# Whole fp32 products instead of partly split ones in a cross-network recommender kernel

**Profiler page.** One profiled execution on the slowest core, in us unless ns is written; L12 is line 12 of the kernel. 1 busy time (PEld: TensorE's weight loads), 2 busy tenths in 40 slices (PEclk: granted clock), 3 DMA queues, 4 the chain that ended last, 5 costly groups with the idle time before them and its releaser, 6 DMA issues.

```text
span 1780.5 us, 16823 instructions
## 1 busy us (share of the span) xinstructions
PE 1506.3 (85%) x4784; PEld 873.7 (49%) x4784; DVE 1445.8 (81%) x922; ACT 498.1 (28%) x596; POOL 1327.6 (75%) x643
## 2 busy tenths in 40 slices
PE   0369598997979889797997979799797988979998
PEld 0135354554545545454553545455454554545555
DVE  1377698796979969697996969889696996969995
ACT  0122132232323323232332323223232332323322
POOL 7778788797978979797897978879797897940000
PEclk9979799898989989898998989999898998989998
DMA  3759477674657757476774647776465775646730
GB/s 88 162 130 207 105 170 169 151 163 110 161 141 169 168 134 169 104 160 146 179 168 109 164 105 162 169 167 156 111 160 130 169 168 136 160 110 157 169 83 1
DMA packets 112746, 255.46 MB, mean 143 GB/s; under 512 B 23674, under 2 KB 54266, under 8 KB 112724
## 3 DMA queue, kind: packets, MB, share of 16 engines
q1 hardware_dynamic: 92244, 249.72, 58.5%
q0 software_dynamic: 20448, 5.45, 3.2%
q10 hardware_dynamic: 32, 0.01, 0.0%
HBM read 236.47 MB, written 18.62 MB: 143 GB/s over the span
## 4 chain that ended last, share of the span: by engine, by line
POOL 71%; issue 11%; PE 11%; DMA 4%; POOLq 0%; ACT 0%; DVE 0%
POOL emb L372 71%; PE acc L700 10%; DMA emb<-in_tbl,ids_now 2%; DMA ids_now<-in_ids 2%; PE ps_m L739 0%; PE ps_m L729 0%; DVE feat_a L596 0%; PE ps_m L725 0%; PE ps_m L747 0%; ACT cur L414 0%; POOLq L126 0%; POOLq L386 0%; PE ps_t L673 0%; ACT hid L435 0%; POOLq L378 0%
## 5 line engine op out<-in xcount | busy, mean ns | idle before, releaser
L372 POOL DMA_INDIRECT emb<-in_tbl,ids_now x624 | 1318.8, 2114 | 222.9 <-issue 187.3
L700 PE MATMUL acc<-prod,w_sb 128*128 128x512 f32 (+1 forms) x2112 | 992.4, 609 | 20.5 <-DVE prod L528 13.7
L528 DVE TENSOR_TENSOR prod<-tile_x,tile_h 128x2048 f32<-128x2048 f32 (+1 forms) x384 | 729.2, 1925 | 13.6 <-PE acc L700 11.1
L700 PEld LDWEIGHTS acc<-prod,w_sb 128*128 128x128 f32 (+1 forms) x2112 | 404.8, 194 | 410.3 <-issue 379.3
L465 ACT ACTIVATE high<-prod 128x1024 fp32r<-128x1024 f32 (+1 forms) x336 | 355.5, 1058 | 830.6 <-DVE prod L528 677.7
L538 DVE TENSOR_TENSOR low<-prod,high 128x1024 fp32r<-128x1024 f32 (+1 forms) x336 | 409.3, 1218 | 194.8 <-ACT high L465 193.9
L700 PE MATMUL acc<-high,w_high 128*128 128x512 f32 (+1 forms) x672 | 343.1, 592 | 0.0
L528 DVE TENSOR_TENSOR prod<-shift_x 117x1024 f32<-117x1024 f32 (+1 forms) x127 | 247.9, 1971 | 92.9 <-DMA shift_x<-x_dram 63.1
L673 PE MATMUL ps_t<-ident_sb,emb 128*128 128x128 f32 (+1 forms) x80 | 22.2, 433 | 243.0 <-DMA emb<-in_tbl,ids_now 243.0
L700 PE MATMUL acc<-high,w_low 128*128 128x512 f32 (+1 forms) x672 | 212.4, 398 | 0.0
L700 PE MATMUL acc<-low,w_high 128*128 128x512 f32 (+1 forms) x672 | 209.3, 393 | 3.2 <-DVE low L538 3.2
(11 more groups left out here) (26 smaller groups left out, 208.3 us busy)
## 6 DMA issues: line engine op xcount, KB each, us to landing
tile_x<-x_dram SPq DMA_DIRECT2D x160, 512.0 KB, 7.9
shift_x<-x_dram SPq DMA_DIRECT2D x465, 156.0 KB
tile_h<-h_dram SPq DMA_DIRECT2D x128, 512.0 KB, 11.9
emb<-in_tbl,ids_now POOLq DMA_INDIRECT x624, 2.3
h_dram<-next_h SPq DMA_DIRECT2D x32, 256.0 KB, 4.1
x_dram<-emb_t SPq DMA_DIRECT2D x30, 256.0 KB
tile_x<-x_dram SPq DMA_DIRECT2D x15, 156.0 KB
x_dram<-emb_t SPq DMA_DIRECT2D x32, 56.0 KB
```

Source lines behind the costliest of these rows:

```text
L372: nc.gpsimd.indirect_dma_start(out=emb[:, f * DIM:(f + 1) * DIM], out_offset=None, in_=tables[f], in_offset=bass.IndirectOffsetOnAxis(ap=i ...
L528: nc.vector.tensor_tensor(prod[0:rows, slot:slot + many, :], a, b, ALU.mult).then_inc(made, many)
L700: last = nc.tensor.matmul(acc[:, cols], stationary, moving[:, cols], start=(c == 0), stop=(c == COUNT[phase[0]] - 1))
```

**Timings so far.**

| what | kernel before |
|---|---|
| times of three runs | 1785.84, 1784.99, 1781.28 us |
| span of the profiled execution | 1780.5 us |
| TensorE products busy | 1506.3 us (85%) |
| VectorE busy | 1445.8 us (81%): multiplications 729.2 + 247.9, subtractions 409.3 |
| ScalarE busy | 498.1 us (28%), of it 355.5 rounding |
| GpSimd busy | 1327.6 us (75%), of it 1318.8 in 624 gathers |
| chain of waits that ended last | GpSimd gathers 71%, TensorE products 10%, issue 11% |
| VectorE, two tiles in one multiplication / one tile / one subtraction | 2.28 / 1.21 / 1.22 us |
| weight loads in a run of whole tiles (four to a tile) | 0.19 us busy, 0.24 us idle before each |
| shortest gather; idle before the next one of a block | 0.94 us; 0.30 us |
| transposition of block 2; of the last block | at 210.8 us; at 1583.0 us |
| granted TensorE clock, mean | 0.933 |

**Reference program.**

```python
e = jnp.stack([tbl_0[ids[:, 0]], ..., tbl_38[ids[:, 38]]], axis=1)      # (2048, 39, 16)
z0 = jnp.einsum('bid,bjd->bdij', e, e).reshape(B, D, 39 * 39)
cur0 = relu(jnp.einsum('bdk,kl->bld', z0, W0))                          # L = 128
next_h, direct0 = jnp.split(cur0, 2, axis=1)
z1 = jnp.einsum('bid,bjd->bdij', e, next_h).reshape(B, D, 39 * 64)
cur1 = relu(jnp.einsum('bdk,kl->bld', z1, W1))
z = jnp.sum(jnp.concatenate([direct0, cur1], axis=1), axis=-1)          # (2048, 192)
h = relu(jnp.concatenate([z, dense_ctx], axis=1) @ W_top1 + b_top1)
h = relu(h @ W_top2 + b_top2)
y = h @ W_top3
```

**Modification.** No tile is split any more. Every product tile goes through TensorE as a whole fp32 product; the roundings on ScalarE, the subtractions on VectorE, the split weights, their buffers and their semaphores are gone, and all 20 weight tiles of layer 1 lie in one buffer. `GROUP` goes from 2 to 1, so each VectorE multiplication makes one tile. The diff, cut to its core:

```diff
-SPLIT = [[1, 3, 4], [2, 7, 9, 12, 14, 16, 18], [2, 4, 7, 9, 12, 14, 16, 18]]
-EITHER = sorted(set(SPLIT[L1_EVEN] + SPLIT[L1_ODD]))
-WHOLE = [c for c in range(N1) if c not in SPLIT[L1_EVEN] or c not in SPLIT[L1_ODD]]
-HIGHS, LOWS = 3, 3
-LAG = 2
-GROUP = 2
-AHEAD = 5
+GROUP = 1
...
-            def round_high(phase, b, rows=PART, only=None):
...
-                    nc.scalar.activation(high[0:rows, (part + i) % HIGHS, :],
-                                         prod[0:rows, (slot + c) % RING, :],
-                                         ACT.Copy).then_inc(high_made, 1)
...
-            def subtract(phase, b, i, c, newest, rows):
...
-                nc.vector.tensor_tensor(low[0:rows, (part + i) % LOWS, :],
-                                        prod[0:rows, (slot + c) % RING, :],
-                                        high[0:rows, (part + i) % HIGHS, :].bitcast(fp32),
-                                        ALU.subtract).then_inc(low_made, 1)
...
-            for weights, w_high, _ in split_weights:
-                nc.vector.tensor_copy(w_high, weights).then_inc(weights_high, 1)
...
-                    if c in SPLIT[phase[0]]:
...
-                        passes = [(w_high[:, w, :], there), (w_low[:, w, :], there),
-                                  (w_high[:, w, :], low[0:rows, (part + i) % LOWS])]
-                    else:
-                        pe.wait_ge(made, n + c + 1)
-                        passes = [(whole(c), here)]
...
+                    pe.wait_ge(made, n + c + 1)
+                    for half in range(COLS // BANK):
+                        cols = slice(half * BANK, (half + 1) * BANK)
+                        last = nc.tensor.matmul(acc[:, cols], w[:, c, :], prod[0:rows, (slot + c) % RING, cols],
+                                                start=(c == 0), stop=(c == COUNT[phase[0]] - 1))
                     last.then_inc(used, 1)
```

More of the change, by code:

```diff
@@ L65, with phases @@
 NEXT_X = 7
-def phases(layers, n, k):
+def phases(layers, n):
     out = []
     for layer in layers:
[L72 to L82, removed]
-def begins(phase, b):
[L87 to L95, removed]
-    else:
[L97 to L100, removed]
+        out.append((layer, n))
+        n += COUNT[layer]
+    return out, n
+PROLOGUE, N_FIRST = phases([L0, L0], 0)
+BLOCK, n_end = phases([L1_EVEN, L0, L1_ODD, L0], N_FIRST)
+N_BLOCK = n_end - N_FIRST
+LAST = phases([L1_EVEN, L1_ODD], N_FIRST)[0]
+assert N_BLOCK % RING == 0
+def begins(phase, b):
+    _, n = phase
+    return n + N_BLOCK * b, n % RING
 def groups(pairs, slot, most):
@@ L119, with cin_kernel @@
 KB = HALF + CTX
-def cin_kernel(nc, ids, tables, ctx_t, w0a, w0b, w1, w1s, b1, b2, wt1a, wt1b, wt2, wt3, ident, out):
-    fp32, fp32r, u32 = mybir.dt.float32, mybir.dt.float32r, mybir.dt.uint32
+def cin_kernel(nc, ids, tables, ctx_t, w0a, w0b, w1, b1, b2, wt1a, wt1b, wt2, wt3, ident, out):
+    fp32, u32 = mybir.dt.float32, mybir.dt.uint32
     ALU, ACT, AX = mybir.AluOpType, mybir.ActivationFunctionType, mybir.AxisListType
@@ L147, in cin_kernel @@
         prod = sb("prod", [PART, RING, COLS])
-        high = sb("high", [PART, HIGHS, COLS], fp32r)
-        low = sb("low", [PART, LOWS, COLS], fp32r)
         direct = sb("direct", [PART, COLS])
@@ L156, in cin_kernel @@
         w0_sb = sb("w0_sb", [K0, N0, CH])
[L157 to L161, removed]
+        w1_sb = sb("w1_sb", [PART, N1, CH])
         feat_a = sb("feat_a", [PART, PART])
@@ L176, in cin_kernel @@
         w0b_sb = prod[0:K0, 0, 0:N0 * CH].rearrange("p (c l) -> p c l", c=N0)
-        w1s_sb = prod[:, 1:3, :].rearrange("p a (c l) -> p (a c) l", l=CH)[:, 0:len(EITHER), :]
         acc0 = ps("acc0", [PART, COLS])
@@ L206, in cin_kernel @@
         used = sem("used")
-        high_made = sem("high_made")
-        low_made = sem("low_made")
-        w1_in = sem("w1_in")
         context_in = sem("context_in")
-        weights_high = sem("weights_high")
-        weights_low = sem("weights_low")
         next_h_ready = sem("next_h_ready")
@@ L300, in _ @@
             sp.dma_start(w0b_sb, w0b).then_inc(w0_in, 16)
-            sp.dma_start(w1s_sb, w1s).then_inc(w1_in, 16)
             sp.dma_start(w1_sb[:, :, :], w1).then_inc(weights_in, 16)
@@ L453, in score @@
                 act.dma_start(out[:, bass.ds(b * PART, PART)], y_now[:, :]).then_inc(y_stored, 16)
-            def round_high(phase, b, rows=PART, only=None):
[L457 to L464, removed]
-                    nc.scalar.activation(high[0:rows, (part + i) % HIGHS, :],
-                                         prod[0:rows, (slot + c) % RING, :],
-                                         ACT.Copy).then_inc(high_made, 1)
-            early = range(AHEAD)
             evacuate_first()
-            round_high(PROLOGUE[0], 0, K0)
-            round_high(PROLOGUE[1], 0, K0, range(2))
             relu0(0, 0, N0, True)
-            round_high(PROLOGUE[1], 0, K0, range(2, N0))
             act.wait_ge(weights_in, 16 * 8)
@@ L478, in body @@
                 even, odd = (BLOCK[0], BLOCK[2]) if more_h else LAST
-                round_high(even, b, only=early)
                 relu0(b, 1, begins(even, b)[0], first)
                 if mlp:
-                    round_high(even, b, only=range(AHEAD, JOIN_DIRECT - 1))
                     hidden1(b - 1)
                 else:
-                    round_high(even, b, only=range(AHEAD, NEXT_X + AHEAD + 1))
                     evacuate(1)
-                    round_high(even, b, only=range(NEXT_X + AHEAD + 1, JOIN_DIRECT - 1))
                 move_dsum(b)
-                round_high(even, b, only=range(JOIN_DIRECT - 1, N1))
-                if more_h:
-                    round_high(BLOCK[1], b, K0)
                 relu1(b, 0, begins(even, b)[0] + N1, first)
-                round_high(odd, b, only=early)
                 if more_h:
                     relu0(b + 1, 0, begins(odd, b)[0])
-                round_high(odd, b, only=range(AHEAD, MLP2 + AHEAD + 1))
                 if mlp:
                     hidden2(b - 1)
-                round_high(odd, b, only=range(MLP2 + AHEAD + 1, NEW_X + AHEAD + 1))
                 if more_x:
                     evacuate(b + 2)
-                round_high(odd, b, only=range(NEW_X + AHEAD + 1, N1))
-                if more_h:
-                    round_high(BLOCK[3], b, K0)
                 relu1(b, 1, begins(odd, b)[0] + N1, first)
@@ L529, in multiply @@
                                         ALU.mult).then_inc(made, many)
-            def subtract(phase, b, i, c, newest, rows):
[L533 to L537, removed]
-                nc.vector.tensor_tensor(low[0:rows, (part + i) % LOWS, :],
-                                        prod[0:rows, (slot + c) % RING, :],
-                                        high[0:rows, (part + i) % HIGHS, :].bitcast(fp32),
-                                        ALU.subtract).then_inc(low_made, 1)
             def layer(phase, b, pairs, operands, rows, before={}, behind={}, most=GROUP):
-                n, k, slot, part = begins(phase, b)
-                made_here, waiting = 0, list(enumerate(SPLIT[phase[0]]))
+                n, slot = begins(phase, b)
+                made_here = 0
                 for group in groups(pairs, slot, most):
@@ L553, in layer @@
                     made_here += len(group)
-                    while waiting and (made_here > waiting[0][1] + LAG or made_here == len(pairs)):
-                        i, c = waiting.pop(0)
-                        subtract(phase, b, i, c, made_here - 1, rows)
                     for c in group:
@@ L678, in transpose, with layer @@
                     last.then_inc(transposed, 1)
-            def layer(phase, b, acc, whole, w_high, w_low, split, rows, behind={}):
-                n, k, slot, part = begins(phase, b)
+            def layer(phase, b, acc, w, rows, behind={}):
+                n, slot = begins(phase, b)
                 for c in range(COUNT[phase[0]]):
-                    here = prod[0:rows, (slot + c) % RING]
-                    if c in SPLIT[phase[0]]:
-                        i, w = SPLIT[phase[0]].index(c), split.index(c)
-                        there = high[0:rows, (part + i) % HIGHS]
-                        pe.wait_ge(high_made, k + i + 1)
-                        passes = [(w_high[:, w, :], there), (w_low[:, w, :], there),
-                                  (w_high[:, w, :], low[0:rows, (part + i) % LOWS])]
-                    else:
-                        pe.wait_ge(made, n + c + 1)
-                        passes = [(whole(c), here)]
-                    for j, (stationary, moving) in enumerate(passes):
-                        if j == 2:
-                            pe.wait_ge(low_made, k + i + 1)
-                        for half in range(COLS // BANK):
-                            cols = slice(half * BANK, (half + 1) * BANK)
-                            last = nc.tensor.matmul(acc[:, cols], stationary, moving[:, cols],
```

(14 more changed lines are left out.)

**Outcome.** New time over old: 0.9368, so faster.

The kernel took 1671.44 us, the median of four runs (1669.33 to 1673.61), against 1784.49 us before: a ratio of 0.9368 with a 95% interval of 0.9354 to 0.9381, or 113 us less. The prediction was 1688 us.

The account below looks back on a forecast made before the run. The prediction took gathers to bound the kernel before and TensorE, at 98.4 us a block, after. Start, 13 blocks and tail summed as 1785 - 15 - 93 + 11 = 1688 us, range 1660 to 1735.

Parts of the forecast that it names:

- the gathers and not TensorE set the pace before: Steady-state blocks before: 105.8 us from one 20 us gather to the next, TensorE idle 12.33 us; chain of waits 71% gathers.
- whole tiles cost TensorE 7.1 us a block: TensorE: 21 of a block's 54 tiles go from split to whole, 0.34 us more each, giving 98.4 us a block.
- one gather passes per step of TensorE: After the change, TensorE paces VectorE's multiplications at one per 1.72 us, and one gather is expected per such step.
- the gathers of a block would need 91 us: Gathers in a block after: 38 x 1.72 + 20.3 + 5 of landing and ids = 91 us, under TensorE's 98.4.
- the 13 blocks: Steady-state blocks: 98.4 us each instead of 105.6, for -93 us.
- The 98.4: TensorE's time per block after: 90.0 us without a wait, 1.3 for the transposition, 7.1 for whole tiles.
- The start: Up to the transposition at 210.8 us: about 15 us earlier, as two gathers were waited for there.
- the tail: The end, already bound by TensorE: 41 split tiles cost +14 us, less 3 of slow clock, +11 in the sum.
- The other side: The change making the kernel slower, chance 0.05; a milder case had 2.0 us a gather, 101 us a block, about 1722 us.
- the strongest rival: Back-to-back single multiplications catch each gather twice: 2.42 us a gather, 117 us a block, 1930 us; no separate chance given.

**Why the prediction was right.**

**The main cause.** In the kernel before, the gathers on GpSimd set the pace at 105.5 us a block, because VectorE ran through long stretches without a pause beside them; after the change VectorE pauses behind most operations, a block's gathers are through in time, and TensorE sets the pace at 97.7 us. The number that shows it: one more pause of 0.21 us a block on VectorE, with all its work and all the split tiles kept, took the kernel before from 1785 to 1647 us, as the gather that had lasted 20.0 us was then through in 2.2. And with only 20 of the 39 gathers in a block, the kernel before took 1553 us, 90.6 us a block.

**That the gathers and not TensorE set the pace before: right.** It was read from TensorE's idle 12.33 us before a transposition and from a stretch in which a block without that wait took 90.0 us. With the subtractions alone left out, the block took 90.8 us.

**That whole tiles cost TensorE 7.1 us a block, 0.34 us for each of 21 tiles: right.** The block went from 90.8 us (without subtractions) to 97.7 (after), 6.9 us. Over the kernel, going from split tiles without subtractions to whole tiles, both with pairs, cost 104 us. So the three parts of the change are -211 us for the subtractions, +104 for the whole tiles and -7 for single multiplications; the change pays only because the first is larger.

**That one gather passes per step of TensorE, one tile in 1.72 us: right,** in the stretches where TensorE paces VectorE: gathers of 1.41 us and 0.30 between them.

**That the gathers of a block would need 91 us, 38 steps of 1.72 us, one long gather with its pause at 20.3 and 5 for landing and ids: one term wrong.** The prediction took the 20 us gather for a fixed cost. It is a gather kept waiting, by 13 VectorE operations that follow each other without a pause; after the change none lasts over 2.0 us, and GpSimd waits some 24 us a block for the transposition (291.5 us in twelve waits). The step had no effect on the time, since TensorE's part was longer either way.

**The size: 17 us too high.** The term mis-sized is the one for the 13 blocks, forecast at -93 us (98.4 against 105.6 us a block) and measured at -101 (97.7 against 105.5). The 98.4 held 1.3 us for a transposition at a granted clock of 0.50 behind its wait; with the wait gone it took 0.71. The start, up to the transposition of block 2, came out at -18 us instead of -15, the tail, from the last transposition on, at +10 against +11. These parts come to -109 between the two profiled spans, where the forecast had -97; the medians are 113 us apart, which makes up nearly all the rest of the 17.

**The other side was underrated.** The prediction named as the strongest rival that single multiplications run back to back catch each gather twice, 1930 us, and held VectorE too idle for that. For the change itself this held. With single multiplications alone and the subtractions kept, the kernel took 1972 us, by another way: one gather of 53.87 us in each block. The change escapes it through either of its halves. Without subtractions, but with split tiles, the kernel took 1574 us; with whole tiles and the same number of subtractions put back on VectorE for nothing, 1681 us. In that run the pauses that end the long gathers, now 15.8 us, are waits of 0.4 us for a buffer that TensorE frees; whether the slower whole tiles alone bring them about, or the missing waits for ScalarE as well, no run shows.

**How far VectorE holds a gather up.** In the kernel before a gather that starts 0.07 us behind a 2.28 us multiplication lasts 3.03 us, and one beside a reduction, which has one input, 0.94 us. The Trainium skill's page "SBUF — State Buffer" states, in "Who interferes with whom", that a VectorE instruction with two inputs in SBUF contends with a GpSimd instruction that reads SBUF; the traces agree, as the gathers read their ids from SBUF. Under "SBUF: two separate sides" the same page of the Trainium skill states that whichever of the two starts first has the shared ports for its whole instruction while the other fully blocks. The traces differ on both sides, and they decide: a gather waited through 13 instructions in the kernel before and through 48 in the one with single multiplications, and a subtraction beside a gather took 1.25 us instead of 1.21.

**What to carry to other kernels.**

Where a kernel has both a chain of indirect DMAs issued by GpSimd (the gathers here) and VectorE operations with two inputs in SBUF, look at the longest gather, not at the mean: in this kernel the one that lasted many VectorE operations showed that VectorE had no pause. A short wait put on VectorE, at the place where the long gather stands, is worth trying: here one new pause of 0.21 us a block brought 138 us, more than the whole change (113 us), and took no work away. And when a change both speeds one engine and slows another, time each half alone: here leaving out the subtractions was worth 211 us, and the whole tiles gave 104 back.

**What the runs showed of the hardware.**

- A gather can be passed over for as long as VectorE's operations overlap by 0.07 us each: 20.0 us over 12 changes of operation in the kernel before, 53.87 us over 47 with single multiplications. It gets in at the first change that is late, by as little as 0.06 us. A gather that starts together with a multiplication is not held up: at 1014.34 us in the kernel before it took 0.94 us.
- Many gathers do pass between two seamless operations (277 of 624 in the kernel before). What makes one miss its turn isn't settled. In the kernel before, in that with subtractions put back, and in 11 blocks of 13 of that with the addition moved, the long one starts 0.07 us after the start of the 0.28 us addition; with single multiplications it starts 0.59 us into an ordinary operation.
- VectorE hardly pays for it: beside a gather a subtraction took 1.25 us instead of 1.21.
- The transposition of five tiles took 1.32 us right behind a wait of 12.33 us, at a granted clock of 0.50 (the lower level, 1.2 GHz), and 0.71 us at 1.00 (2.4 GHz) with no wait ahead of it.
